# A new order of the jobs between the last MLP and the last attention

### What does this kernel compute?

```python
# third layer: the adapter, rank 8, maps made from the condition
y = jnp.einsum('btd,bdr->btr', x, a1)      # "a1"
y = jnp.einsum('btr,bdr->btd', y, bb1)     # "g"
y = jax.nn.gelu(y, approximate=False)
y = jnp.einsum('btd,bdr->btr', y, a2)      # "a2"
y = jnp.einsum('btr,bdr->btd', y, bb2)     # "f2"
x = y + x
...
# fourth layer
h = _sln(x, w, ...)                         # norm "fn", then scale and shift "n3"
qkv = (h @ Wqkv.T + bqkv).reshape(B, N, num_heads, hd, 3)   # "qk3", "v3"
energy = jnp.einsum('bhqd,bhkd->bhqk', q, k)                # once for the maxima ("mx"), once for exp
att = jax.nn.softmax(energy, axis=-1) / D ** 0.5
out = jnp.einsum('bhqk,bhkd->bhqd', att, v)
```

### What was edited?

Inside batch 1's chain the first six max jobs are taken out, but for two behind it: `mx` 0 and 1 now stand behind v jobs 1 and 3. `g` comes before v job 0, `bm` (a bias row times a weight) behind `a2`, and `fn` right behind `f2`, whose jobs on VectorE end with the norm's statistics; q/k jobs 6 and 7 and v job 1 follow `fn`. Batch 1's eight q/k jobs are followed by two max jobs each as before (2 to 17 instead of 6 to 21), and its v jobs now by two each instead of one; the turn `tm` of the first unit's maxima moves from behind the sixth of these q/k jobs to behind the first v job. The number of max jobs ahead of the attention stays 26.

```diff
-SCHED += [("x2", 1), ("qk3", 4), ("a1", 1), ("bt", 0), ("v3", 0), ("g", 1), ("mx", 0), ("mx", 1), ("qk3", 5), ("bm", 0), ("a2", 1),
-          ("qk3", 6), ("f2", 1), ("mx", 2), ("fn", 1), ("mx", 3), ("qk3", 7), ("vp", 0), ("v3", 1), ("v3", 2), ("mx", 4), ("n3", 1),
-          ("v3", 3), ("mx", 5)]
-EARLY = 6
+SCHED += [("x2", 1), ("qk3", 4), ("a1", 1), ("bt", 0), ("g", 1), ("v3", 0), ("qk3", 5), ("a2", 1), ("bm", 0), ("f2", 1), ("fn", 1),
+          ("qk3", 6), ("qk3", 7), ("vp", 0), ("v3", 1), ("mx", 0), ("n3", 1), ("v3", 2), ("v3", 3), ("mx", 1)]
+EARLY = 2
...
 for j in range(QJOBS):
-    SCHED.append(("qk3", QJOBS + j))
-    for i in range(2):
-        if EARLY >= UNIT + 2 and ("tm", 0) not in SCHED:
-            SCHED.append(("tm", 0))
-        SCHED.append(("mx", EARLY))
-        EARLY += 1
-assert ("tm", 0) in SCHED
-SCHED += weave([("v3", TWO + j) for j in range(TWO)], [("mx", EARLY + j) for j in range(TWO)])
-SCHED += [("mx", n) for n in range(EARLY + TWO, LEAD)]
+    SCHED += [("qk3", QJOBS + j), ("mx", EARLY), ("mx", EARLY + 1)]
+    EARLY += 2
+assert EARLY == UNIT + 2
+for j in range(TWO):
+    SCHED += [("v3", TWO + j), ("mx", EARLY), ("mx", EARLY + 1) if j else ("tm", 0)]
+    EARLY += 2 if j else 1
+SCHED += [("mx", n) for n in range(EARLY, LEAD)]
```

### Where does the old version spend its time?

The page is one execution under the profiler, slowest core; times in us unless marked ns, Lnnn a source line. Parts: engine busy times, 40 slices in busy tenths (PEclk is TensorE's granted clock), DMA queues, the critical chain, the costliest instruction groups (busy, mean ns, idle before and its releaser), DMA issues.

```text
span 871.3 us, 13609 instructions
## 1 busy us (share of the span) xinstructions
PE 824.4 (95%) x5112; PEld 536.8 (62%) x5112; DVE 675.7 (78%) x1139; ACT 479.6 (55%) x873; POOL 237.9 (27%) x377
## 2 busy tenths in 40 slices
PE   5999999999999999999977989999999999999993
PEld 3668888988987998888946643333333333333342
DVE  7998667778558678647429979999999999999377
ACT  4746222143433443344434468888888888888760
POOL 4433412203003003111313530333333333333411
PEclk9999999999999999999987999999999999999998
DMA  8613132110000000000497700515050505100102
GB/s 311 259 50 98 50 98 99 49 54 1 1 1 1 2 1 1 1 1 1 160 185 166 292 2 2 93 21 93 21 94 21 93 21 98 24 24 21 27 25 73
DMA packets 30919, 57.43 MB, mean 66 GB/s; under 512 B 7229, under 2 KB 15153, under 8 KB 30851
## 3 DMA queue, kind: packets, MB, share of 16 engines
q1 hardware_dynamic: 25924, 50.69, 21.4%
q0 software_dynamic: 4928, 5.86, 2.9%
HBM read 39.26 MB, written 14.91 MB: 62 GB/s over the span
## 4 chain that ended last, share of the span: by engine, by line
PE 79%; DVE 10%; ACT 4%; DMA 2%; issue 2%; POOL 1%; SPq 1%; DVEq 0%; ACTq 0%
PE PA L1613 15%; PE PA L1624 15%; PE PD L1380 9%; PE PA L1358 8%; PE PD L1584 7%; PE PA L1469 5%; PE PD L1438 4%; PE PA L1425 3%; PE PA L1535 2%; PE PA L1299 2%; PE PD L1682 1%; PE PA L1459 1%; DVE ST L1780 1%; DMA STKR<-qk_terms 1%; PE PA L1546 1%
## 5 line engine op out<-in xcount | busy, mean ns | idle before, releaser
L2154 DVE TENSOR_REDUCE NMX<-PD 128x2 f32<-128x1024 f32 x256 | 302.0, 1221 | 33.6 <-PE PD L1584 28.3
L1160 ACT ACTIVATE R<-PA 128x512 f32<-128x512 f32 x512 | 266.9, 602 | 69.4 <-PE PA L1613 67.6
L1613 PE MATMUL PA<-STKR 50*128 50x512 f32 x512 | 183.8, 449 | 4.2 <-ACT R L1160 2.7
L1613 PEld LDWEIGHTS PA<-STKR 50*128 50x128 f32 x512 | 81.9, 185 | 151.3 <-ACT R L1160 141.8
L1584 PE MATMUL PD<-STKR 48*128 48x512 f32 x512 | 148.1, 452 | 3.0 <-DMA STKR<-qk_terms 2.5
L1094 ACT ACTIVATE R<-PA,VEC 128x512 f32<-128x512 f32 x64 | 43.6, 690 | 97.1 <-PE PA L1358 84.6
L1380 PE MATMUL PD<-WHR,HSR 128*128 128x256 f32 x512 | 95.0, 285 | 0.5 <-DVE HSR L2000 0.5
L1380 PEld LDWEIGHTS PD<-WHR,HSR 128*128 128x128 f32 x512 | 82.1, 191 | 5.7 <-issue 1.6
L1358 PE MATMUL PA<-XSR,WHR 128*128 128x512 f32 x256 | 80.8, 397 | 4.2 <-issue 2.0
L1999 DVE CAST HSR<-R 128x512 fp32r<-128x512 f32 x64 | 28.3, 442 | 59.9 <-ACT R L1094 59.9
L1584 PEld LDWEIGHTS PD<-STKR 48*128 48x128 f32 x512 | 60.7, 186 | 22.2 <-DVE NMX L2154 9.0
(11 more groups left out here) (318 smaller groups left out, 1289.6 us busy)
## 6 DMA issues: line engine op xcount, KB each, us to landing
STKR<-qk_terms SPq DMA_DIRECT2D x32, 384.0 KB, 8.9
R<-in_l_w SPq DMA_DIRECT2D x8, 1024.0 KB, 5.0
qk_terms<-PARTS SPq DMA_DIRECT2D x16, 512.0 KB, 3.0
W<-in_w SPq DMA_DIRECT2D x4, 1024.0 KB, 10.2
qk_terms<-PARTS SPq DMA_DIRECT2D x16, 256.0 KB, 3.3
S<-row_reciprocals POOLq DMA_DIRECT2D x56, 64.0 KB, 2.2
X<-in_x SPq DMA_DIRECT2D x4, 512.0 KB, 9.0
XT<-S POOLq DMA_DIRECT2D x56, 32.0 KB, 1.8
```

The costliest lines, as they stand in the source:

```text
L1160: act.activation(PB[:, n % 2, j, :], PA[:, e % NEB, :], ACT.Exp).then_inc(s_exp3, 1)
L1613: pe.matmul(PA[:, e % NEB, :], KS[rows, slot(gg), jj, kt * P:(kt + 1) * P], QS[rows, slot(gg), jj, c * HALF:(c + 1) * HALF], start=True, s ...
L2154: ve.tensor_reduce(out, PD[:, o:o + NROW, :], axis=AX_X, op=ALU.max, negate=True).then_inc(s_mred, 1)
```

### How long did it take before?

| | before |
|---|---|
| time, median of 3 | 874.12 us (873.91 to 874.35) |
| the profiled execution: its own time, its span | 873.24 us, 871.3 us |
| TensorE matmul, busy | 824.4 us (95%) |
| VectorE, busy | 675.7 us (78%) |
| ScalarE, busy | 479.6 us (55%) |
| GpSimd, busy | 237.9 us (27%) |
| chain that ended last, TensorE's share | 79% |

### Did it help?

Change in run time: -0.52%.

The changed kernel takes 870.0 us (868.84 to 871.42, 4 runs) against 874.24 for the kernel before in the same comparison: ratio 0.9948, 95% interval 0.9925 to 0.997. It is faster by 4.2 us, not by the 10 that were forecast. The profiled execution is the longest of the four runs (871.42 us, span 869.6).

What follows compares the result with a forecast made beforehand. No engine is full; the kernel waits on batch 1's adapter chain, link by link, with TensorE's queue in order. 7.5 + 4.2 - 2 = 10 us gained, so 864 us, range 859.5 to 869.5.

Steps and rivals of the forecast that it cites:

- 7.5 us from the chain: Batch 1's adapter chain: without waiting max jobs, the second expansion f2 starts at about 447.5 instead of 454.98, 7.5 us earlier.
- 2 us for moved max jobs: Four max jobs come back in the stretch that is full on TensorE, at about 0.49 us each: 2 us lost.
- second gain of 4.2 us: Batch 1's norm behind the statistics: 1.2 us for the max job, some 3 from GpSimd's fills coming later than most of it.
- 1.2 us of the max job: Ahead of batch 1's norm: the norm no longer waits for a max job, 1.2 us of the 4.2 us.
- turned rows: Maxima's rows turned later, 7.8 us ahead of the attention instead of 12.7; the DMA behind them may add a microsecond.
- attention as unchanged: The attention behind batch 1's q/k and v jobs: itself unchanged, no gain or loss counted.
- feared other side: Stores of batch 1's parts and third stack pile up in busy queues, turned rows come late: 876.5 us; slower had 0.05.

### Why was the prediction right in direction and wrong in size?

The forecast summed 7.5 us from the chain and 4.2 us behind it, less 2 us for moved max jobs: 10. In the profiled executions the chain gave 7.3 us, the part behind it nothing; 1.7, 1.8 and 2.1 us were given back, and 1.7 us were left (4.2 by the medians).

- **The main cause of the gain: two max jobs no longer stand in batch 1's adapter chain.** There they waited for the DMA of the operand stack at the head of TensorE's queue, and the chain's next links with them. The second expansion (f2) starts 7.3 us earlier, 447.70 instead of 454.98; 7.5 had been forecast from the waits of the kernel before. With those two jobs alone put back behind the first expansion, the way from the transposes that open the chain to f2 takes 19.9 us again (12.8 without them, 20.6 before the change), and the kernel takes 878.5 us, 8.5 more than the changed kernel and slower than the kernel before it. Some 1.6 us of the chain's gain, between the second down-projection and f2, stayed in that run: they came from the other jobs that were moved.
- **The step that failed: the second gain of 4.2 us, behind the statistics, did not come.** The forecast read rightly that the eight tiles of the norm took 7.3 us while GpSimd filled the v padding beside them, where batch 0's took 3.13. It then took the fills to come "later than most of the norm", since two q/k jobs had been put in front of them, and it left out GpSimd's own part of those two jobs. But the norm's second half waits for GpSimd's last reciprocal root, and as that half starts GpSimd goes on at once with two subtractions for the q/k jobs (2.53 us) and the four fills (4.3 us). The half took 6.87 us where four tiles alone take 1.35. The 1.2 us of the max job that had stood ahead of the norm did come, and were lost in it: the norm ended 7.2 us earlier than before, no more than the chain had given, so 0 of the 4.2 us.
- This is shown. With the fills alone moved into an idle time of GpSimd, that half takes 3.27 us and the kernel 866.9 us; with the subtractions made to wait as well, the half takes 1.38 us and the kernel 865.5 us, near the 864 of the forecast (these last 1.4 us of time are within the noise, the half's length is not). The Trainium skill, SBUF — State Buffer, section Who interferes with whom, says that tensor_scalar in a two-port mode and GpSimd exclude each other for a whole instruction and do not share. That the tiles run in that mode no row shows; the trace agrees with the rule for the large instructions (1.38 us for four tiles with GpSimd idle, 6.87 beside its subtractions and fills); GpSimd's small ones of 128x4, the reciprocal root's, ran beside the first four tiles without stretching them (1.35 us).
- **A price that was left out: a second v job behind the wait for the norm.** TensorE waited 6.06 us for that half (5.45 for the whole norm before), and as before its granted clock fell to 0.50 meanwhile. Behind the wait now stand two v jobs instead of one, most of them at 1.2 GHz. Batch 1's first q/k job came 5.5 us earlier instead of 7.2. Before the change, max and v jobs had been done in the shadow of these waits; taking them out of the chain moved them to where they are paid for.
- **The price of the moved max jobs was right in size, by luck.** From the first q/k job to the attention it is 30.9 us instead of 29.1: 1.8 us for four max jobs, 2 had been forecast. But the forecast had priced their matmuls on TensorE, whose busy time there grew by only 0.4 us (28.8 instead of 28.4); its waits for VectorE's maxima grew from 0.3 to 2.1 us. The turned rows, 8.8 us ahead of the attention, held up nothing.
- **The rest is the clock at the attention's start, where the forecast took the attention as unchanged.** The attention starts 3.8 us earlier in the profiled executions, its end is 1.7 us earlier: its first steps ran at half clock for nearly 10 us instead of 3. Neither of two suspects brings time back: with the wait for the activation table cut from 1.79 to 0.51 us the steps stay slow and the kernel takes 871.8 us; with one max job behind each v job, as before, the clock is down for 3 us only, but the kernel takes 872.0. With the fills alone moved and the jobs of this stretch left as in the changed kernel, it was down for about 5.6 us. The profiled execution was the longest of four (871.42 of 868.84 to 871.42), so the loss is not the same in each. What makes the clock fall there stays open.
- **The feared other side** was that stores and stack loads pile up. They do, once the norm is fast: with the subtractions waiting, ScalarE stands 7.29 us for a store. TensorE's way from the first q/k job to the attention did not lengthen by more than 0.8 us, so it did not set the time.

### What carries over to other kernels?

A job that fills a gap must not wait for anything in the queue of an engine that the chain needs next: two small jobs that waited for a DMA cost 7 us of TensorE's in-order queue. When a chain is made shorter, ask what now runs beside its next link: here GpSimd's subtractions and fills met exactly the VectorE instructions that they stop, and three of the four expected microseconds came only when the fills were moved into an idle time. And a long wait of TensorE is paid for twice, the second time in the clock of what follows: behind the wait of 6.06 us a v product took 0.41 us instead of 0.28 for the next 4 us or so.

### What did the runs show of the hardware that was not expected?

- A VectorE instruction can be held for longer than one GpSimd instruction. In the changed kernel the longest tile of the norm took 3.09 us against a usual 0.40, while no GpSimd instruction beside it took more than 1.85: from 457.6 us it stood through most of a subtraction and the whole fill behind it. That reads as if GpSimd's next instruction passed the waiting one; no run tests it.
- VectorE's two-input subtraction meets GpSimd as well: with GpSimd's subtractions of q/k 6 and 7 moved behind the norm, two of the instructions that follow on VectorE took 2.63 us together instead of 1.28.
- The spread between runs of one kernel (868.84 to 871.42 us) goes with the mean granted clock of the execution: 0.986 in the two shorter ones, 0.983 in the two longer.
